# Edge aggregation on TensorE: message as the stationary side, one-hot as the moving side, in two passes of a graph network kernel

**Trace summary.** How to read it: one execution, slowest core, us unless ns; L and a number is a source line. 1 busy time by engine, 2 the same in 40 slices (tenths; PEclk the granted TensorE clock), 3 DMA queues, 4 the chain that set the end, 5 groups by cost and what they waited for, 6 DMA issues and landing times. The chain is left out here.

```text
span 3914.1 us, 77542 instructions
## 1 busy us (share of the span) xinstructions
PE 2849.4 (73%) x26070; PEld 2077.2 (53%) x26153; DVE 3002.7 (77%) x6620; ACT 1387.9 (35%) x2574; POOL 1056.8 (27%) x819
## 2 busy tenths in 40 slices
PE   0068898971384186077499996799999499949995
PEld 0046666651122022022399995456665399949995
DVE  6989998976897897899577774655554599968887
ACT  0035555550252153054399992344444000000000
POOL 0046565553675785776000000000000000000000
PEclk9999999985697598599599997899999599979997
DMA  8947777774695396287377760222221143313331
GB/s 310 377 146 191 210 205 201 209 202 152 195 294 168 107 294 202 73 286 254 108 223 223 220 196 15 60 57 55 56 55 45 32 105 106 95 45 89 88 92 42
DMA packets 437606, 595.46 MB, mean 152 GB/s; under 512 B 80735, under 2 KB 329524, under 8 KB 436846
## 3 DMA queue, kind: packets, MB, share of 16 engines
q1 hardware_dynamic: 402478, 473.16, 41.5%
q0 software_dynamic: 25536, 54.97, 4.6%
q10 hardware_dynamic: 9216, 62.44, 3.9%
HBM read 355.03 MB, written 229.59 MB: 149 GB/s over the span
## 5 line engine op out<-in xcount | busy, mean ns | idle before, releaser
L1134 PE MATMUL psum<-a_probs,z 128*65 128x512 f32 (+1 forms) x1050 | 446.1, 558 | 143.8 <-DVE a_probs L1067 143.8
L494 POOL DMA_INDIRECT slots<-h,idx x256 | 437.7, 1710 | 254.2 <-DMA h<-recs 184.0
L1694 DVE TENSOR_SCALAR rp_hot_dst<-rp_ramp,slot_key 128x696 bf16<-128x696 f16 x900 | 293.4, 396 | 252.9 <-PE psum L1833 252.9
L1102 ACT ACTIVATE a_tops<-a_tops,a_s_low 128x1024 f32<-128x1024 f32 (+2 forms) x300 | 283.9, 946 | 567.6 <-DVE a_tops L1058 567.6
L874 POOL DMA_INDIRECT slots<-bc_rec,idx x400 | 387.5, 969 | 258.1 <-ACT bc_rec L834 157.0
L1134 PEld LDWEIGHTS psum<-a_probs,z 128*65 128x65 f32 x1050 | 121.8, 138 | 468.5 <-DVE a_probs L1067 301.1
L1058 DVE SCALAR_TENSOR_TENSOR a_tops<-table,a_s_rest,big 128x1024 f32<-128x1024 f32 (+2 forms) x300 | 306.3, 1021 | 31.2 <-DMA big<-shift_rows 31.2
L1824 PE MATMUL psum<-rp_hot_dst,rp_msg 128*128 128x184 bf16 (+1 forms) x1717 | 323.9, 309 | 6.4 <-ACT rp_by_relation L1775 1.4
L1765 ACT ACTIVATE rp_msg<-psum 128x384 bf16<-128x384 f32 x456 | 221.4, 486 | 282.8 <-PE psum L1810 282.8
L1067 DVE SCALAR_TENSOR_TENSOR a_probs<-a_tops,a_counts 128x1024 f32<-128x1024 f32 (+2 forms) x300 | 287.4, 960 | 0.5 <-issue 0.5
L1527 PE MATMUL psum<-ep_msg,ep_hot_dst 128*90 128x131 f32 x1800 | 258.1, 279 | 6.4 <-ACT ep_msg L1453 6.0
(11 more groups left out here) (461 smaller groups left out, 6041.8 us busy)
## 6 DMA issues: line engine op xcount, KB each, us to landing
a_counts<-edge_counts SPq DMA_DIRECT2D x150, 512.0 KB
slots<-big ACTq DMA_DIRECT2D x60, 1012.5 KB
ep_rec<-slots SPq DMA_DIRECT2D x60, 1012.5 KB, 5.7
edge_counts<-bc_counts SPq DMA_DIRECT2D x12, 3125.0 KB
hot_rows<-ep_hot_src SPq DMA_DIRECT2D x300, 96.0 KB, 4.9
rp_hot_src<-hot_rows SPq DMA_DIRECT2D x300, 96.0 KB, 1.9
sp_hot_src<-hot_rows SPq DMA_DIRECT2D x300, 96.0 KB, 2.0
sq_hot_src<-hot_rows SPq DMA_DIRECT2D x300, 96.0 KB, 2.0
```

The costliest lines, as they stand in the source:

```text
L494: pool.indirect_dma_start(k.slots, bass.IndirectOffsetOnAxis(k.idx[:, at:at + 1], 0), self.rows[y][:, t, :], None).then_inc(self.scattered ...
L1102: nc.scalar.activation(tops[:, cols], tops[:, cols], ACT.Exp, bias=s_low[:, s:s + 1])\
L1134: last = nc.tensor.matmul(sums[:, a:b], k.z[:, s, 0:D + 1], probs[:, a:b], start=s == 0, stop=True, skip_group_check=True)
L1694: v.tensor_scalar(hot_dst[:, q % HOT_SLOTS, :], ramp[:, :], k.slot_key[:, q:q + 1], None, ALU.is_equal)\
```

**Old kernel.**

| | value |
|---|---|
| median of the timed runs | 3900.98 us |
| the profiled execution, its own time | 3915.81 us |
| its span in the trace | 3914.1 us |
| mean granted TensorE clock | 0.889 |
| chunks of the near pass, first to last add-up | 3120.2 to 3416.5 us |
| chunks of the far pass, first to last add-up | 3505.7 to 3857.9 us |
| VectorE one-hot of a chunk, 128x270, near / far, median | 430 / 441 ns |
| VectorE message of a chunk, 128x384, near / far, median | 558 / 557 ns |
| ScalarE copy of a triple's sums, 90x384, mean | 486 ns |
| ScalarE idle before that copy, near / far pass in all | 295.0 / 352.0 us |
| look-up matmul record, 128x66 moving (near), median | 193 ns |

**Reference program.**

```python
def _gcn(x, src, tgt, w, W, b, n):
    h = x @ W.T
    deg = segment_sum(w, tgt, num_segments=n) + 1.0
    dinv = where(deg > 0, rsqrt(deg), 0.0)
    norm = dinv[src] * w * dinv[tgt]
    agg = segment_sum(h[src] * norm[:, None], tgt, num_segments=n)
    return agg + h * (dinv * dinv)[:, None] + b

wp = where(edge_weight >= 0, edge_weight, 0.0)
wn = where(edge_weight < 0, -edge_weight, 0.0)
h = relu(_gcn(x, src, tgt, wp, W1p, b1p, n) - _gcn(x, src, tgt, wn, W1n, b1n, n))
out = relu(_gcn(h, src, tgt, wp, W2p, b2p, n) - _gcn(h, src, tgt, wn, W2n, b2n, n))
```

**Modification.** In the near and far passes the two operands of the add-up trade places: the message (128 columns) is stationary, the one-hot (90 columns) moves, and PSUM holds the sums turned, [128, 3, 90]. Once a triple is summed, ScalarE copies the turned sums to SBUF (`take_sums`), TensorE turns them back with three transposes (`turn`), and ScalarE copies the result to `totals` (`evacuate`). One PSUM bank goes from the look-ups (six to five) to the turned-back sums. ScalarE makes the target one-hot of every odd chunk, as relu(1 - (lane - target)^2), in four instructions; VectorE makes those of the even chunks. The "edges" pass keeps its form.

```diff
--- before.py
+++ after.py
@@ -1181,13 +1181,14 @@
     DST_SLOTS, MSG_SLOTS, SUM_SLOTS, HOT_SLOTS = 4, 4, 3, 8
     edges = kind == "edges"
     KEY_BANKS = 2 if edges else 0
-    ROW_BANKS = 6 - KEY_BANKS
+    ROW_BANKS, TURNED = (4, None) if edges else (5, 5)
     slots = lambda a, c: a[:, c * SLOTS:(c + 1) * SLOTS]
     with ExitStack() as ctx, semaphores(nc, tag) as sem:
         sb = lambda name, shape, dt=FP32: ctx.enter_context(nc.sbuf_tensor(f"{tag}_{name}", shape, dt))
         described, spelled, hot_made, looked_up = sem("described"), sem("spelled"), sem("hot_made"), sem("looked_up")
         rows_taken, msg_made, dst_made = sem("rows_taken"), sem("msg_made"), sem("dst_made")
         added, evacuated, step = sem("added"), sem("evacuated"), sem("step")
+        dst_made_act, dst_squared, sums_out, turned = sem("dst_made_act"), sem("dst_squared"), sem("sums_out"), sem("turned")
         rec_in = [sem(f"rec_in{y}") for y in range(LOADS)]
         left_in, left_idx, left_rows = sem("left_in"), sem("left_idx"), sem("left_rows")
         left_hot, left_msg, left_sum, left_step = sem("left_hot"), sem("left_msg"), sem("left_sum"), sem("left_step")
@@ -1200,6 +1201,9 @@
             rec = sb("rec", [P, LOADS, FILL * SLOTS, REC])
             sums = sb("sums", [P, SUM_SLOTS, SLOTS, FIELD])
             square = sb("square", [P, 2, SLOTS * P])
+        else:
+            sums_t = sb("sums_t", [P, 2, SLOTS, BIN_ROWS])
+            dst_square = sb("dst_square", [P, 2, SLOTS, BIN_ROWS])
         hot_src = sb("hot_src", [P, HOT_SLOTS, SLOTS * P], BF16)
         msg = sb("msg", [P, MSG_SLOTS, SLOTS, cols])
         if kind == "near":
@@ -1234,7 +1238,16 @@
             return k.psum[:, KEY_BANKS + n % ROW_BANKS, 0:SLOTS * found].rearrange("p (s c) -> p s c", c=found)
 
         def sum_bank(j):
-            return k.psum[0:BIN_ROWS, 6 + j % 2, 0:SLOTS * cols].rearrange("p (w c) -> p w c", c=cols)
+            if edges:
+                return k.psum[0:BIN_ROWS, 6 + j % 2, 0:SLOTS * cols].rearrange("p (w c) -> p w c", c=cols)
+            return k.psum[:, 6 + j % 2, 0:SLOTS * BIN_ROWS].rearrange("p (w c) -> p w c", c=BIN_ROWS)
+
+        def turned_bank():
+            return k.psum[0:BIN_ROWS, TURNED, 0:SLOTS * cols].rearrange("p (w c) -> p w c", c=cols)
+
+        def by_act(c):
+
+            return not edges and c % 2 == 1
 
         with nc.Block() as block:
             @block.sync
@@ -1414,7 +1427,8 @@
                 for c in range(NCHUNK):
                     if edges and c % FILL == 0 and c // FILL + READ_AHEAD < NCHUNK // FILL:
                         describe(c // FILL + READ_AHEAD)
-                    hot_target(c)
+                    if not by_act(c):
+                        hot_target(c)
                     if kind == "near" and c + 1 < NCHUNK:
                         weigh(c + 1)
                     message(c)
@@ -1469,13 +1483,44 @@
                                          scale=-1.0).then_inc(hot_made, 1)
 
                 def evacuate(j):
+                    act.wait_ge(*((added, (j + 1) * NT) if edges else (turned, j + 1)))
+                    if j >= 2:
+                        act.wait_ge(placed[j % 2], parts_placed(j % 2, j))
+                    nc.scalar.activation(totals[:, j % 2, :, :], sum_bank(j) if edges else turned_bank(), ACT.Copy)\
+                        .then_inc(evacuated, 1)
+
+                def take_sums(j):
                     act.wait_ge(added, (j + 1) * NT)
                     if j >= 2:
-                        act.wait_ge(placed[j % 2], parts_placed(j % 2, j))
-                    nc.scalar.activation(totals[:, j % 2, :, :], sum_bank(j), ACT.Copy).then_inc(evacuated, 1)
+                        act.wait_ge(turned, j - 1)
+                    nc.scalar.activation(sums_t[:, j % 2, :, :], sum_bank(j), ACT.Copy).then_inc(sums_out, 1)
+
+                def hot_target(c):
+                    n = c // 2
+                    if n >= 2:
+                        act.wait_ge(dst_made_act, n - 1)
+                    for s in range(SLOTS):
+                        at = c * SLOTS + s
+                        last = nc.scalar.activation(dst_square[:, n % 2, s, :], k.bin_lane[:, :], ACT.Square,
+                                                    bias=k.slot_dst[:, at:at + 1], scale=-1.0)
+                    last.then_inc(dst_squared, 1)
+                    if c >= DST_SLOTS:
+                        act.wait_ge(added, c - DST_SLOTS + 1)
+                    act.wait_ge(dst_squared, n + 1)
+                    nc.scalar.activation(hot_dst[:, c % DST_SLOTS, :, :], dst_square[:, n % 2, :, :], ACT.Relu,
+                                         bias=k.ones[:, 0:1], scale=-1.0).then_inc(dst_made_act, 1)
 
                 nc.scalar.preload_act_table(ACT.Copy)
-                for c in range(-SPELL_AHEAD, NCHUNK):
+                if not edges:
+                    for c in range(NCHUNK):
+                        if by_act(c):
+                            hot_target(c)
+                        if c % NT == 1 and c > NT:
+                            take_sums(c // NT - 1)
+                        if c % NT == 4 and c > NT:
+                            evacuate(c // NT - 1)
+                    take_sums(NTRIPLE - 1)
+                for c in range(-SPELL_AHEAD, NCHUNK if edges else 0):
                     ahead = c + SPELL_AHEAD - 1
                     if edges and c >= 0:
                         rectify(c)
@@ -1519,15 +1564,27 @@
 
                 def add_up(c):
                     j, i = c // NT, c % NT
-                    pe.wait_ge(dst_made, c + 1)
-                    pe.wait_ge(msg_made if edges else rows_taken, c + 1)
+                    if edges:
+                        pe.wait_ge(dst_made, c + 1)
+                        pe.wait_ge(msg_made, c + 1)
+                    else:
+                        pe.wait_ge(dst_made_act if by_act(c) else dst_made, c // 2 + 1)
+                        pe.wait_ge(rows_taken, c + 1)
                     if i == 0 and j >= 2:
-                        pe.wait_ge(evacuated, j - 1)
+                        pe.wait_ge(evacuated if edges else sums_out, j - 1)
                     for s in range(SLOTS):
-                        last = nc.tensor.matmul(sum_bank(j)[:, s, :], hot_dst[:, c % DST_SLOTS, s, :],
-                                                msg[:, c % MSG_SLOTS, s, :], start=i == 0 and s == 0, stop=True,
-                                                skip_group_check=True)
+                        hot, got = hot_dst[:, c % DST_SLOTS, s, :], msg[:, c % MSG_SLOTS, s, :]
+                        last = nc.tensor.matmul(sum_bank(j)[:, s, :], hot if edges else got, got if edges else hot,
+                                                start=i == 0 and s == 0, stop=True, skip_group_check=True)
                     last.then_inc(added, 1)
+
+                def turn(j):
+                    pe.wait_ge(sums_out, j + 1)
+                    if j >= 1:
+                        pe.wait_ge(evacuated, j)
+                    for s in range(SLOTS):
+                        last = nc.tensor.transpose(turned_bank()[:, s, :], sums_t[:, j % 2, s, :], k.ident[:, :])
+                    last.then_inc(turned, 1)
 
                 for c in range(-SPELL_AHEAD, NCHUNK):
                     if KEY_BANKS and c + SPELL_AHEAD < NCHUNK:
@@ -1536,6 +1593,10 @@
                         look_up(c + LOOK_AHEAD)
                     if c >= 0:
                         add_up(c)
+                    if not edges and c % NT == 1 and c > NT:
+                        turn(c // NT - 1)
+                if not edges:
+                    turn(NTRIPLE - 1)
 
                 left_count = pe.value_load(k.left_tiles[0:1, 0:1], min_val=1, max_val=EPAD // P)
                 with pe.Fori(0, left_count) as i:
@@ -1544,7 +1605,7 @@
                     pe.sem_inc(fence, 1)
                     main = min(left_cols, H)
                     for t in range(NT):
-                        if t // 4 == 6 and t % 4 == 0:
+                        if t // 4 == 5 and t % 4 == 0:
                             pe.wait_ge(evacuated, NTRIPLE)
                         for piece in range(3):
                             last = nc.tensor.matmul(k.psum[:, t // 4, t % 4 * P:t % 4 * P + main], left_dst[:, t, :],
```

**After the run.** Slower: a run takes 0.52% more time than it did.

The changed kernel takes 3926.35 us, the median of 10 runs, against 3903.86 us for the kernel before in 10 runs: the ratio is 1.0052, interval [1.0035, 1.007]: about 20 us slower by the ratio (14 to 27 by its interval), and 22.5 us between the two medians. The profiled execution spans 3921.4 us at a granted clock of 0.891.

The account below looks back on a forecast made before the run. It took TensorE to set the pace or tie in both signed passes, with VectorE also full in the near pass. Near gain -5, transposes +9, ends +2 gave +6, less a little overlap: 3904 us, range 3878 to 3922.

Parts of the forecast that it names:

- The step that the swap saves nothing, since the longer side sets the distance: Add-ups, both signed passes: moving 90 columns for 128 but loading 128 for 90 saves nothing; far pass 0.
- The step that the wider loads cost nothing: Far pass add-ups: loading 128 columns in place of 90 entered at 0, at worst a few us more.
- The step that the near pass gains 5 us (0 to 12) once VectorE is freed: Near pass: TensorE's own chunk 0.94 us against 0.981, so 0 to 12 us come back, likeliest 5.
- The turning: Both signed passes: 36 transposes a pass at about 0.12 us add 9 us; turning itself waits little.
- ends: Each pass's end: a second copy of 0.49 us with the transposes, some 2 us in all.
- a deduction for overlap: Sum of the terms, +6: a little less because transposes overlap, giving 3904 us.
- The other side: Add-ups: load hidden, 38 fewer moving columns save 115 us, less 11: about 3800 us; chance of faster 0.25.

**Why the prediction was wrong, and where it was right.**

The prediction said 3904 us, range 3878 to 3922, a small loss of 3 us on the 3900.98 us then known. The kernel took 3926.35 us against 3903.86: 0.52% slower, above the range. Two terms failed: a gain of 5 us in the near pass that was not there, and wider weight loads entered at 0 that cost 7.5 us.

**Main cause.** In these passes TensorE has no slack (busy for 100 of 100 us in the near and in the far window before), and the change put work on it and took none off. Trading the operands made six f32 weight loads of a chunk 128 columns wide instead of 90. The distance of the f32 matmuls went by their longer side: 113 ns from start to start with 90 stationary and 128 moving columns, 115 ns with 128 and 90, and 85 ns with 90 and 90. So the 38 columns saved on the moving side bought nothing and each record came 2 ns later: 12.5 ns a chunk, 7.5 us over 600. Turning the sums back added 0.33 us of transposes to each triple and about 1.0 us at the end of each pass, together 9.2 us. With all one-hots made by VectorE again and the swap kept, the kernel was 18.1 us slower than before; with the swap kept and the turning left out, 8.4 us slower; with ScalarE's one-hots alone, the ratio was 0.9992, interval [0.9981, 1.0004].

**The step that the swap saves nothing, since the longer side sets the distance: right.** It was read from records elsewhere in the kernel, 128 stationary by 64 moving at 275 ns against 90 by 128 at 273. After the change the record was 275 ns. Loading only 90 columns, which leaves 38 of 128 columns of the sums out, brought it to 243 ns and the chunks down by 0.19 us, and the kernel to 0.9808 of the time before. The Trainium skill's page "TensorE: Matmul & The Clock Gate", section "LDWEIGHTS (loading the stationary operand)", puts a load at its columns divided by 1.2, in ns; worked out from that, as an estimate, 107 for 128 columns and 75 for 90. The 31.5 ns between the two runs agree with that difference of 32; the measured distances between loads, 112 and 80 ns, lie 5 ns above.

**The step that the wider loads cost nothing ("0, at worst a few us more" in the far pass): mis-sized, and left out of the sum.** The prediction had read 275 against 273 ns for the records and 0.111 against 0.102 us for the distance between loads, and entered 0. It measured 7.5 us. The record lengths gave the right size, 2 ns x 3600 records; the load distances would have given 9 ns x 3600 = 32 us, as in the kernel before the matmuls, 113 ns apart, set the pace and not the loads.

**The step that the near pass gains 5 us (0 to 12) once VectorE is freed: wrong.** It put TensorE's own near chunk at 0.94 us, by taking 9 x 62 moving columns at 0.43 ns from the far chunk. That 0.43 ns is a difference in the length of records (219 against 193 ns), and no distance was taken for it. The distances differ by less: far and near chunks are 1.1815 - 0.985 = 0.1965 us apart, 22 ns for each of nine look-ups and not 27. With VectorE freed and nothing else changed the near pass stayed at 296.3 us, so 0.985 us was TensorE's own time already. The prediction allowed that TensorE was close to its own bound there, but put that bound 0.045 us too low.

**The turning: right in its parts.** Transposes were put at 9 us, ends at 2 us; the traces show 0.33 us a triple, 7.2 us inside the passes, and 2 us at the ends. Inside the passes the transposes waited for nothing, where little was forecast. Leaving the turning out gave back 9.8 us.

**Not in the sum: the clock.** The near pass begins at a granted clock of 0.5, the lower level of 1.2 GHz, after 39 us in which TensorE had no work. It stayed there for about 5 us before the change and about 11 us after it, which is 2.7 us in one pair of traces. How many near chunks ran at 1.87 us differs from kernel to kernel: four after the change, three with the swap and VectorE's one-hots, five with the swap and no turning, and one before and with ScalarE's one-hots alone. But the kernel that loads 90 columns is swapped and turned too, and it had one slow chunk and a part (1.51 and 1.14 us, where 0.81 is its chunk at the full clock). So the swap by itself does not bring the delay. What does was not tried and stays open, and so does whether other executions do the same: there is one trace of each, and the timed runs of the changed kernel spread over 30 us, those of the kernel before over 12.

Sum as it was: -5 + 9 + 2 and 0 for the loads, some 3 us after a deduction for overlap. Sum as measured: 0 + 7.2 + 2.0 + 7.5 + 2.7 = 19.4 us, against about 20 us measured (14 to 27 by the interval). Without the clock it is 16.7 us, still inside that interval, so the timed runs do not show whether the clock's part belongs to the change.

**The other side,** a hidden load and 115 us gained, did not come. With 90 columns on both sides the kernel was 75 us faster than before, so what pays here is to shorten the longer side. That kernel leaves out 38 columns of the sums and is no replacement.

**What to carry to other kernels.**

Before trading the two sides of an f32 matmul, compare the longer side before and after: 90 by 128 and 128 by 90 cost nearly the same here, and anything that turns the result back is then pure cost on the same engine. Where two engines are full in the same window, work out each one's own time per unit from distances in the timeline (start to start over 20 units or more), not from differences in record length, and take a gain from freeing one only if the other is shown to be shorter. Take the starts of the matmuls for it: loads can come in closer bunches than the matmuls that they serve. A difference of 2 ns in a record that occurs 3600 times is 7 us: it belongs in the sum.

**What the runs showed of the hardware.**

- The length of a TensorE record followed its longer side: f32 128 stationary by 90 moving took 275 ns, 90 by 128 took 273 ns, and 90 by 90 took 243 ns. From start to start of matmuls in a run of six it was 115, 113 and 85 ns; from load to load 112, 102 to 105 and 80 ns. The wide load is slightly dearer than the wide move (2 ns a record).
- Records of loads of 128 columns lasted 98 ns in bf16 and 192 ns in f32 (medians). The Trainium skill's page "TensorE: Matmul & The Clock Gate", section "Weight-path perf modes — Fast Weight Load (FWL) and DoubleRow", says that the fast load needs 128 columns and a type other than FP32; the two numbers agree with that.
- Taking 16 points of busy share from VectorE and putting ScalarE at 68% of the window beside it changed no other engine's pace: TensorE put 1528 records into 100 us against 1529.
